# Dispatched rows moved undivided with their sum, the token maximum by pairs, and GpSimd's combine subtraction in four pieces

## The edit

Three things, in one diff. (1) ScalarE copies the dispatched rows and their sum Z undivided, two groups in one instruction, and the DMAs move 193 columns. VectorE's reciprocals of Z are gone. The expert norm takes Z into its epsilon: rstd = (var + eps Z^2)^-0.5, with two more small GpSimd multiplications per batch, and writes into the old xs buffers (ehn) and no longer in place. (2) The token maximum over the 8 groups was one strided reduction; it is now three maxima of pairs of groups, each 128 x 396, and one last 128 x 198. (3) GpSimd's combine subtraction, one instruction over 128 x 1584, is now four over 128 x 396. The cut diff:

```diff
@@ -104,11 +104,12 @@
         ein = [sb(f"ein{j}", [128, GE * YW]) for j in range(SJ)]
         ones = sb("ones", [TT, 128])
-        xs = sb("xs", [128, SJ, EMB])
+        xs = sb("xs", [128, SJ, YW])
         LT = sb("LT", [128, SJ, TOK])
         Td = sb("Td", [128, SJ, TOK])
         CT = Td
         tok_part = sb("tok_part", [128, TOK])
+        tok_pair = sb("tok_pair", [128, 2, TOK])
         tok_max = sb("tok_max", [TT, 2])
         tok_bc = sb("tok_bc", [128, TOK])
         tok_diag = sb("tok_diag", [TT, 2, TT])
@@ -821,14 +821,10 @@
             @staticmethod
             def rows(act, i, k):
-                act.wait_ge(rz_ready, i * 4 + k + 1)
-                o = seg(6 + k % 2, EMB + 1)
-                for u in range(2):
-                    j = 2 * k + u
-
+                act.wait_ge(Xs_ready, i * 4 + k + 1)
+                for j in (2 * k, 2 * k + 1):
                     wait_past(act, ein_loaded[j], i * 16)
-                    x_ = act.activation(xs[:, j, :], o[:, u, 0:EMB], ACT.Copy, scale=rz[:, j:j + 1])
-                x_.then_inc(xs_ready, 1)
+                act.activation(xs[:, 2 * k:2 * k + 2, :], seg(6 + k % 2, YW), ACT.Copy).then_inc(xs_ready, 1)
         SLOT_PARTS = (slice(0, SJ // 2), slice(SJ // 2, 3 * SJ // 4), slice(3 * SJ // 4, SJ))
@@ -855,8 +851,16 @@
             def tokpart(dve, i):
+                dve.wait_ge(LT_copied, (i + 1) * 4)
+                dve.tensor_tensor(tok_pair[:, :, :], LT[:, 0:2, :], LT[:, 2:4, :], ALU.max).then_inc(tpair_ready, 1)
+                for j in range(4, SJ, 2):
+                    dve.wait_ge(tpair_ready, i * (SJ // 2 - 1) + j // 2 - 1)
+                    dve.tensor_tensor(tok_pair[:, :, :], tok_pair[:, :, :], LT[:, j:j + 2, :],
+                                      ALU.max).then_inc(tpair_ready, 1)
+                dve.wait_ge(tpair_ready, (i + 1) * (SJ // 2 - 1))
+
                 wait_past(dve, tpartT_ready, i)
-                dve.tensor_reduce(tok_part[:, :], LT[:, :, :].rearrange("p j t -> p t j"), AX.X,
+                dve.tensor_tensor(tok_part[:, :], tok_pair[:, 0, :], tok_pair[:, 1, :],
                                   ALU.max).then_inc(tpart_ready, 1)
             @staticmethod
@@ -871,24 +875,14 @@
                                           ALU.mult)
                 d.then_inc(tdiag_ready, 1)
-            @staticmethod
-            def dispatch(dve, i, k):
-
-                n = i * 4 + k + 1
-                dve.wait_ge(Xs_ready, n)
-                dve.reciprocal(rz[:, 2 * k:2 * k + 2], seg(6 + k % 2, EMB + 1)[:, :, EMB]).then_inc(rz_ready, 1)
-
-
-
-
         PE_ORDER = ["a.s0", "n.spread", "n.x3", "e.embed0", "a.s1", "e.embed1", "m.turn2", "a.s2", "m.l0", "a.p0",
-                     "m.shift1", "m.slot2", "m.shift2", "a.weigh0", "e.spread0", "e.spread1", "a.weigh1", "m.x0",
-                     "m.x1", "m.tokpart", "e.k", "m.tokmax", "a.proj", "m.x2"]
+        DVE_ORDER = ["a.s0", "m.norm2", "a.s1", "a.s2", "e.embed", "e.norm1", "m.slot0", "m.slot1",
+                     "m.shift1", "m.slot2", "m.shift2", "a.weigh0", "e.spread0", "e.spread1", "a.weigh1", "m.tokpart",
+                     "e.k", "m.tokmax", "a.proj"]
         PE_LAST = ["a.s0", "n.spread", "n.x3", "a.s1", "m.turn2", "a.s2", "m.l0", "a.p0", "m.l1", "a.p1", "m.l2",
                    "m.l3", "a.p2", "a.w0", "m.dturn", "a.w1", "m.x0", "m.x1", "a.proj", "m.tokmax", "m.spread",
@@ -1041,17 +1034,16 @@
                     dve_moe.tokmax(dve, i - 1)
                 elif s in ("m.shift1", "m.shift2"):
                     dve_moe.shift(dve, i - 1, int(s[7]))
-                elif s[:3] == "m.x":
-                    dve_moe.dispatch(dve, i - 1, int(s[3]))
         def pool_combine(pool, i):
             pool.wait_ge(tbc_copied, i + 1)
             pool.wait_ge(LT_copied, (i + 1) * 4)
             pool.wait_ge(TdT_ready, 2 * (i + 1))
-            pool.tensor_tensor(CT[:, :, :], LT[:, :, :],
-                               tok_bc[:, :].unsqueeze(1).broadcast_to([128, SJ, TOK]),
-                               ALU.subtract).then_inc(U_ready, 1)
+            for j in range(0, SJ, 2):
+                c = pool.tensor_tensor(CT[:, j:j + 2, :], LT[:, j:j + 2, :],
+                                       tok_bc[:, :].unsqueeze(1).broadcast_to([128, 2, TOK]), ALU.subtract)
+            c.then_inc(U_ready, 1)
         def pool_shift(pool, i):
@@ -1088,7 +1080,7 @@
             sp.wait_ge(xs_ready, i * 4 + k + 1)
             for j in (2 * k, 2 * k + 1):
-                sp.dma_start(ein[j][i:128:B, 0:GE * EMB], xs[:, j, :]
+                sp.dma_start(ein[j][i:128:B, :], xs[:, j, :]
                              ).then_inc(ein_loaded[j], 16)
         def store_combine(sp, i):
@@ -1118,9 +1111,11 @@
         est = sb("est", [128, NX, 6])
         emv = sb("emv", [128, NX, 2])
         eve = sb("eve", [128, NX])
+        ezz = sb("ezz", [128, NX])
         ers = sb("ers", [128, NX])
         ehT = [sb(f"ehT{u}", [128, 3, 128]) for u in range(NT)]
+        ehn = [xs[:, 2 * u:2 * u + 2, :].rearrange("q j f -> q (j f)")[:, 0:2 * EMB] for u in range(NN)]
         hid = [sb(f"hid{u}", [128, 2, HC, 128]) for u in range(2)]
         ys = [sb(f"ys{u}", [128, 2, EMB]) for u in range(NY)]
@@ -1162,7 +1158,12 @@
         def rows(n):
-            return ein[n // GE][:, n % GE * EMB:(n % GE + 1) * EMB]
+            return ein[n // GE][:, n % GE * YW:n % GE * YW + EMB]
+
+        def row_sums(g):
+
+            j = BATCHES[g].start // GE
+            return ein[j][:, :].rearrange("q (n f) -> q n f", f=YW)[:, BATCHES[g].start % GE:(BATCHES[g].stop - 1) % GE + 1, EMB]
         def store_outputs(sp, p):
             sp.wait_ge(Y_copied, p + 1)
@@ -1180,10 +1181,9 @@
                 pe.wait_ge(ehn_ready, 2 * (p + 1))
                 wait_past(pe, ehT_ready, p - 1)
-                e = 2 * p % GE
                 for c in range(3):
                     mm = pe.transpose(ps[:, turn_bank(p), c * 128:(c + 1) * 128],
-                                      ein[2 * p // GE][:, e * EMB + c * 128:e * EMB + (c + 1) * 128], ident[:, :])
+                                      ehn[p % NN][:, c * 128:(c + 1) * 128], ident[:, :])
                 mm.then_inc(eh_turned, 1)
             @staticmethod
@@ -1255,8 +1255,12 @@
             @staticmethod
             def norm(dve, n):
                 dve.wait_ge(ers_ready, next(g for g, ns in enumerate(BATCHES) if n in ns) + 1)
-                dve.tensor_scalar(rows(n), rows(n), emv[:, n, 0:1], ers[:, n:n + 1], ALU.subtract,
-                                  ALU.mult).then_inc(ehn_ready, 1)
+                wait_past(dve, eh_turned, n // 2 - NN + 1)
+                if n % 2 == 0 and n < 2 * NN:
+                    for j in (n, n + 1):
+                        dve.wait_ge(ein_loaded[j], B * 16)
+                dve.tensor_scalar(ehn[n // 2 % NN][:, n % 2 * EMB:(n % 2 + 1) * EMB], rows(n), emv[:, n, 0:1],
+                                  ers[:, n:n + 1], ALU.subtract, ALU.mult).then_inc(ehn_ready, 1)
             @staticmethod
             def turned(dve, p):
@@ -1295,8 +1299,13 @@
         def pool_rstd_rows(pool, g):
             ns = slice(BATCHES[g].start, BATCHES[g].stop)
+            pool.wait_ge(ein_loaded[BATCHES[g].start // GE], B * 16)
+            pool.tensor_tensor(ezz[:, ns], row_sums(g), row_sums(g), ALU.mult).then_inc(ezz_ready, 1)
+            pool.wait_ge(ezz_ready, 2 * g + 1)
+            pool.tensor_tensor(ezz[:, ns], ezz[:, ns], eps_ln[:, 0:len(BATCHES[g])], ALU.mult).then_inc(ezz_ready, 1)
+            pool.wait_ge(ezz_ready, 2 * g + 2)
             pool.wait_ge(emv_ready, g + 1)
-            pool.tensor_tensor(eve[:, ns], emv[:, ns, 1], eps_ln[:, 0:len(BATCHES[g])], ALU.add).then_inc(eve_ready, 1)
+            pool.tensor_tensor(eve[:, ns], emv[:, ns, 1], ezz[:, ns], ALU.add).then_inc(eve_ready, 1)
             pool.wait_ge(eve_ready, g + 1)
             pool.tensor_tensor(ers[:, ns], eve[:, ns], minus_half[:, 0:len(BATCHES[g])], ALU.pow).then_inc(ers_ready, 1)
```

More of the change, by code:

```diff
@@ L171, in vit_tower @@
         E = sbp(phase_a, "E", [TT, 2, SLOTS])
-        rz = sbp(phase_a, "rz", [128, SJ])
         w1_loaded = [sem(f"w1_loaded{u}") for u in range(NW1)]
@@ L352, in vit_tower @@
         smax_ready = sem("smax_ready")
+        tpair_ready = sem("tpair_ready")
         tpart_ready = sem("tpart_ready")
@@ L366, in vit_tower @@
         Xs_ready = sem("Xs_ready")
-        rz_ready = sem("rz_ready")
         xs_ready = sem("xs_ready")
@@ L888, in vit_tower @@
                      "a.p1", "m.l2", "m.l3", "e.turn1", "a.p2", "m.dturn", "e.qk", "m.x0", "m.x1", "e.v", "m.x2"]
-        DVE_ORDER = ["a.s0", "n.x3", "m.norm2", "a.s1", "a.s2", "e.embed", "e.norm1", "m.slot0", "m.slot1",
-                     "m.shift1", "m.slot2", "m.shift2", "a.weigh0", "e.spread0", "e.spread1", "a.weigh1", "m.x0",
-                     "m.x1", "m.tokpart", "e.k", "m.tokmax", "a.proj", "m.x2"]
```

(8 more changed lines are left out.)

## The computation

```python
h = concat(cls_tok, patches @ W + b + pos)          # 198 tokens of 192 features
h = h + attention(layernorm(h))                     # 12 heads of 16, causal
x = layernorm(h)
logits = x . phi_n                                  # [tokens, 64 experts x 16 slots]
D = softmax(logits, over tokens)                    # dispatch
C = softmax(logits, over all 1024 slots)            # combine
Xs = einsum(x, D)                                   # rows of the slots
hdn = (Xs - mean) * rsqrt(var + 1e-5) * g + b       # per row, then per expert
hdn = gelu(hdn @ w1 + b1)
Ys = hdn @ w2 + b2
h = h + einsum(Ys, C)
```

## Where the time went without the edit

| | us |
|---|---|
| time, median of 2 runs (564.21 to 564.26) | 564.24 |
| the profiled execution's own time | 561.67 |
| its span on the slowest core | 559.9 |
| PE busy | 495.9 (89%) |
| DVE busy | 374.4 (67%) |
| ACT busy | 246.2 (44%) |
| POOL busy | 120.8 (22%) |
| chain that ended last: PE / DMA / DVE / ACT | 29% / 28% / 24% / 12% |

### One profiled run, no edit

The page is one execution under the profiler, slowest core; times in us unless marked ns, Lnnn a source line. Parts: engine busy times, 40 slices in busy tenths (PEclk is TensorE's granted clock), DMA queues, the critical chain, the costliest instruction groups (busy, mean ns, idle before and its releaser), DMA issues.

```text
span 559.9 us, 9798 instructions; the slowest of 8 cores (549.5 to 559.9 us)
## 1 busy us (share of the span) xinstructions
PE 495.9 (89%) x3694; PEld 461.8 (82%) x3694; DVE 374.4 (67%) x868; ACT 246.2 (44%) x604; POOL 120.8 (22%) x113
## 2 busy tenths in 40 slices
PE   6377699999999999999979888899899999979997
PEld 6376588888988889888768887799898889968997
DVE  1157788989979899798995735964765666532131
ACT  0033548486484864848656243333233333324000
POOL 4035041433414234142341211210101110100000
PEclk8768989999999999999988989899899999989999
DMA  7501000140231402312025125999999999999011
GB/s 197 156 1 44 1 1 1 31 130 1 58 102 32 127 1 58 102 37 79 1 68 177 31 85 157 325 271 270 271 268 273 285 280 284 287 275 240 27 56 33
DMA packets 39514, 71.68 MB, mean 128 GB/s; under 512 B 4012, under 2 KB 29036, under 8 KB 39372
## 3 DMA queue, kind: packets, MB, share of 16 engines
q1 hardware_dynamic: 38348, 69.90, 44.7%
q10 hardware_dynamic: 1120, 1.17, 0.9%
HBM read 51.57 MB, written 6.89 MB: 104 GB/s over the span
## 4 chain that ended last, share of the span: by engine, by line
PE 29%; DMA 28%; DVE 24%; ACT 12%; issue 3%; POOL 2%; SPq 1%; ACTq 1%; DVEq 0%; POOLq 0%
DMA ein<-ys 20%; PE ps L1310 7%; ACT S L554 6%; DVE den L666 5%; PE ps L399 4%; DVE tok_part L859 4%; PE ps L784 4%; DMA xn<-in_b 4%; DMA cys<-ys 3%; ACT PT L563 3%; PE ps L460 2%; PE ps L439 2%; DVE ys L1278 2%; SPq L1175 1%; DVE qk_twice L609 1%
## 5 line engine op out<-in xcount | busy, mean ns | idle before, releaser
L1235 ACT ACTIVATE hid<-ps,b1T 128x128 f32<-128x128 f32 x192 | 53.1, 376 | 107.3 <-PE ps L1207 107.3
L554 ACT ACTIVATE S<-S,mn 99x99 f32<-99x99 f32 x192 | 61.9, 407 | 26.1 <-DVE mn L653 26.0
L1278 DVE COPY ys<-ps 128x384 f32<-128x384 f32 x32 | 17.8, 557 | 59.9 <-DMA ein<-ys 52.8
L700 POOL TENSOR_TENSOR k_rest<-qk_twice,k_high 32x594 fp32r<-32x594 f32 x24 | 33.2, 1384 | 71.1 <-ACT k_high L533 69.9
L738 PE MATMUL ps<-xn2T,phiT 96*128 96x198 f32 x256 | 48.3, 338 | 0.0
L784 PE MATMUL ps<-xn,E 99*128 99x193 f32 x256 | 46.5, 330 | 0.1
L738 PEld LDWEIGHTS ps<-xn2T,phiT 96*128 96x128 f32 x256 | 44.0, 194 | 0.2
L784 PEld LDWEIGHTS ps<-xn,E 99*128 99x128 f32 x256 | 41.8, 190 | 1.3 <-ACT E L818 0.3
L1223 PE MATMUL ps<-ew,hid 128*128 128x192 f32 x216 | 40.7, 341 | 0.0
L1201 PE MATMUL ps<-ehT,ew 128*128 128x128 f32 x312 | 39.5, 276 | 0.7 <-DVE ehT L1269 0.7
L1201 PEld LDWEIGHTS ps<-ehT,ew 128*128 128x128 f32 x312 | 38.7, 193 | 0.9 <-issue 0.9
(11 more groups left out here) (127 smaller groups left out, 966.4 us busy)
## 6 DMA issues: line engine op xcount, KB each, us to landing
ew<-in_w SPq DMA_DIRECT2D x44, 576.0 KB, 10.8
early<-in_w SPq DMA_DIRECT2D x20, 576.0 KB, 11.3
ein<-xs SPq DMA_DIRECT2D x64, 96.0 KB, 2.2
combine_scratch<-Td SPq DMA_DIRECT2D x7, 792.0 KB, 3.7
CT_all<-combine_scratch SPq DMA_DIRECT2D x7, 792.0 KB, 11.2
ein<-ys SPq DMA_DIRECT2D x56, 96.0 KB, 7.2
early<-in_xT SPq DMA_DIRECT2D x8, 588.0 KB, 6.0
out<-h_all SPq DMA_DIRECT2D x8, 148.5 KB
```

Source lines behind the costliest of these rows:

```text
L554: p = act.activation(s, s, ACT.Exp, bias=mn[:, t, n:n + 1], scale=-1.0)
L700: pool.tensor_tensor(head_keys(k_rest, g), qk_twice[32 * g:32 * (g + 1), 1, :, :], head_keys(k_high, g), ALU.subtract).then_inc(k_split_po ...
L1235: g = act.activation(hid[p % 2][:, u, m, :], ps[:, hidden_bank(p, u), m * 128:(m + 1) * 128], ACT.Gelu, bias=b1T[:, m, 2 * p + u:2 * p + u ...
```

## On the chip

Change in run time: +3.2%.

The changed kernel is slower. The ratio of its time to that of the kernel before is 1.0319, with a 95% interval of 1.0281 to 1.0357, about 18 us on 564 us. The medians over all runs are 586.29 us (11 runs) and 566.24 us (10 runs); they include executions, of either kernel, in which some cores had a lower mean granted clock, which the ratio leaves out.

A forecast was written before the change was run, and what follows sets the result against it. It took each turn of the eight-image stage as a ring of three engines, VectorE, TensorE and ScalarE, not one engine's load. Sum: 564.2 + 12 - 3 = 573 us, range 556 to 578.

The forecast's parts named there:

- VectorE and GpSimd take turns: Token maximum, six full turns: pair maxima and GpSimd's k_rest alternate one instruction each, ending near 212.4 instead of 210.36, 2 us more.
- TensorE sets the pace as before: Eight-image stage, from the transposes after the token maximum: TensorE, then ScalarE, then VectorE set the pace; +12 us over six turns.
- About 3 us back: Sum of three gains of about 1 us each: last image's token maximum, norm behind the combine subtraction, reciprocals before the experts.
- a free token maximum in the last turn: Last image's turn: no k_rest runs beside its token maximum, so about 1 us comes back.
- a shorter norm behind the split subtraction: Norm standing 2.60 us behind GpSimd's undivided combine subtraction: about 1 us back, on the chain only once, near 287.
- no reciprocal hops: Before the experts: about 1 us of reciprocal hops comes back, an estimate.
- The other side: Six turns: maxima slip between GpSimd's pieces, TensorE gains 0.97 us each, plus 3 us; kernel 555.5 us; no separate chance given.

## Looking back

### Why the prediction was wrong

The main cause of the measured loss is the pair maxima, in two halves of one size. They run while GpSimd subtracts into k_rest, wait for it one instruction each, and so end 1.7 us later than the reduction did; and TensorE, which waits for them, then stands idle 2.65 us instead of 0.97, falls to its lower clock in most turns, and there does the next 2.62 us of matmuls in 4.29. That is 3.4 us a turn in the mean over six turns and eight cores, 20 us, less 3 us of small gains; the trace has the experts begin 18.8 us later, and the ratio says 18 us. With the strided reduction put back alone and everything else of the change kept, the kernel is at 1.0011 (0.9977 to 1.0045) of the time before.

- *That VectorE and GpSimd take turns, which makes the maxima end 2 us late.* Right, and 1.69 us in size. Two maxima beside k_rest took 3.21 us, and 1.18 us where GpSimd was idle. With GpSimd held back in every turn the four took 2.1 us in all. The Trainium skill states in "SBUF — State Buffer", section "Who interferes with whom", that a VectorE instruction with two SBUF inputs contends with a GpSimd instruction that reads SBUF, while a tensor_reduce never contends on this chip. The same page, section "Summary: rules for kernel authors", has it that the second of such a pair to issue is blocked until the first finishes. The trace agrees: the pair maxima took 1.28 to 1.6 us each beside k_rest and 0.56 us alone, and the strided reduction of 1584 elements took 3.00 us beside k_rest and 2.97 us in the last image's turn, where GpSimd was idle.
- *That from there on TensorE sets the pace as before, so that the delay costs what it lasts: 12 us in six turns.* This is the step that failed. It put what a longer wait does to the matmuls behind it at nothing, and so took their duration from the trace of a kernel in which that wait was short. In the changed kernel the granted clock behind it was 0.73 and 0.54 instead of 1.00 in the turn read, and TensorE's next two steps, the value projection and the dispatch, lost 1.67 us there, and 10 us in the six turns of a core. With 2.0 us of filler matmuls in the wait they ran at 1.00 and took 2.62 us, and the ratio came down to 1.0112 (1.0058 to 1.0166). With a second reduction in the kernel before, and none of the change, TensorE stood idle 2.80 us, the clock fell to 0.64, and the same 1.67 us were lost. DMAs beside them are not what made them slow: in the kernel before they ran at 1.00 while the DMAs moved 139 and 142 GB/s, and in the changed one at 0.73 and 0.54 beside 44 GB/s and none. The Trainium skill has a case of this kind in "TensorE: Matmul & The Clock Gate", section "HAM oscillation — how this bites in real kernels": a wait between bursts that lets the clock fall again in every round of a loop. Here it fell in 42 of 48 turns: in the first full turn of six of the eight cores it stayed at 1.00 behind the same 2.65 us.
- *About 3 us back: a free token maximum in the last turn, a shorter norm behind the split subtraction, no reciprocal hops.* Right in the sum, as far as one trace shows: 3.1 us. The norm on the chain of the last full turn took 1.75 us instead of 2.60, the last image's token maximum 2.2 instead of 3.0. A term was left out: the subtraction in four pieces is itself on the chain once, and took 3.70 us instead of 3.29. With the strided reduction back alone, which takes the gain at the last token maximum away, the eight cores were 2.2 us faster from the first token maximum to the experts in the mean; the time did not show it. What took it back, ahead of that stretch and behind it, stays open.
- *The other side, that the maxima slip in without waiting and the kernel takes 555.5 us.* Did not happen: TensorE waited 2.65 us for them in every full turn of every core.
- *The range, 556 to 578 us, with 0.75 on a change within 2% and 0.20 on slower by more.* The direction was right; the range ended below the measured 3.2%, because every term in it was a delay and none a clock.

Two expectations of the experiments fell too. Filler of 4.0 us a turn instead of 2.0 outlasted the wait, and gave no gain in the time (ratio 1.0326), though the experts began 7.7 us earlier than in the changed kernel. And GpSimd's subtractions put behind the token maximum made the maxima fast, 2.1 us, but gave TensorE a new wait of 2.25 us in front of the scores with the clock at 0.61 behind it, so that the kernel took 579.15 us in its one execution.

### What to carry to other kernels

Before one instruction is cut into several with two SBUF inputs, look at what GpSimd does at that time: the reduction that looked slow, 2.93 us, was immune to it, and the faster form, 2.1 us alone, took 4.9. When a wait of TensorE is on the chain, count what it does to the clock behind it as well as its length; here 1.7 us of delay cost 3.4 in the mean. Where such a wait can't be removed, put work of TensorE's own that is ready into it: one step moved ahead of the wait brought the kernel from 3.2% to 0.6% or 0.7% above the time before, in one execution, with nothing added.

### What the runs showed of the hardware that was not expected

- TensorE's granted clock stayed at 1.00 behind idle stretches of 0.65, 0.97 and 1.35 us in all 48 full turns of a run each, and was 0.73, 0.64 and 0.61 in the 2.4 to 2.7 us behind idle stretches of 2.65, 2.80 and 2.25 us.
- The same idle stretch does not always have the same price. Behind 2.65 us the next 2.78 us of work took 4.36 to 4.46 us in 26 of 48 turns, 5.42 or 5.43 in 14, 3.77 and 3.93 in two, and 2.78 or 2.79 in six, all of these six in the first full turn of a core. What decides between them was not settled.
- GpSimd gives way as VectorE does: its three k_rest subtractions took 4.54 us beside the pair maxima, and 4.12 beside the reduction.
